# Sixteen heads on TensorE: norms, denominators, expansions, features and fold moved to column groups, row groups and quadrants of the array

**Profile.** The page is one execution under the profiler, slowest core; times in us unless marked ns, Lnnn a source line. Parts: engine busy times, 40 slices in busy tenths (PEclk is TensorE's granted clock), DMA queues, the critical chain, the costliest instruction groups (busy, mean ns, idle before and its releaser), DMA issues.

```text
span 778.1 us, 9817 instructions; the slowest of 8 cores (775.8 to 778.1 us)
## 1 busy us (share of the span) xinstructions
PE 754.2 (97%) x3856; PEld 344.9 (44%) x3856; DVE 266.1 (34%) x322; ACT 211.2 (27%) x293; POOL 24.4 (3%) x34
## 2 busy tenths in 40 slices
PE   3889999999999999999999999999999999999997
PEld 1345555554433344444444444444444444444443
DVE  2445545234446689822301302203103103013013
ACT  1234435344555533332031030130120220220210
POOL 4000000000000000000000000000000000000000
PEclk9899999999999999999999999999999999999999
DMA  8998003094300033330024150033420051603014
GB/s 115 152 165 118 1 1 109 9 179 140 109 1 1 1 55 56 54 55 1 1 40 68 17 92 1 1 54 55 61 48 0 1 80 29 108 38 153 28 55 162
DMA packets 30219, 46.88 MB, mean 60 GB/s; under 512 B 1488, under 2 KB 17872, under 8 KB 30176
## 3 DMA queue, kind: packets, MB, share of 16 engines
q0 software_dynamic: 23280, 29.46, 25.4%
q1 hardware_dynamic: 6896, 16.80, 6.0%
HBM read 67.33 MB, written 8.39 MB: 97 GB/s over the span
## 4 chain that ended last, share of the span: by engine, by line
PE 92%; DMA 5%; DVE 1%; POOL 1%; issue 1%; ACT 0%; DVEq 0%; ACTq 0%; POOLq 0%
PE PA L170 30%; PE PB L170 21%; PE PD L170 20%; PE PC L170 17%; DMA xst<-xT 5%; PE PB L349 1%; PE PC L312 1%; PE PC L259 1%; DVE M_bf L768 0%; PE PB L323 0%; ACT q_c L554 0%; POOL wk_bf L955 0%; POOL wv_bf L955 0%; POOL xst L955 0%; DVE u L695 0%
## 5 line engine op out<-in xcount | busy, mean ns | idle before, releaser
L170 PE MATMUL PB<-u,qt_sb 128*128 128x512 bf16 x512 | 115.7, 379 | 0.0
L170 PE MATMUL PA<-u,qt_sb 128*128 128x512 bf16 x512 | 115.7, 379 | 0.0
L170 PE MATMUL PC<-wq_bf,qt_sb 128*128 128x512 bf16 x512 | 115.7, 379 | 0.0
L170 PE MATMUL PD<-wq_bf,qt_sb 128*128 128x512 bf16 x512 | 115.7, 379 | 0.0
L682 ACT ACTIVATE wq_bf<-PB,b_sb 128x1024 bf16<-128x1024 f32 x32 | 35.6, 1113 | 265.9 <-PE PB L170 265.9
L942 DVE TENSOR_TENSOR x_sb<-x_sb,PC 128x1024 f32<-128x1024 f32 x24 | 29.3, 1222 | 200.1 <-PE PC L170 200.1
L170 PEld LDWEIGHTS PB<-u,qt_sb 128*128 128x128 bf16 x512 | 50.2, 98 | 60.3
L170 PEld LDWEIGHTS PA<-u,qt_sb 128*128 128x128 bf16 x512 | 50.2, 98 | 60.3
L170 PEld LDWEIGHTS PD<-wq_bf,qt_sb 128*128 128x128 bf16 x512 | 50.0, 98 | 60.5
L170 PEld LDWEIGHTS PC<-wq_bf,qt_sb 128*128 128x128 bf16 x512 | 50.0, 98 | 60.5
L170 PE MATMUL PA<-u,wk_bf 128*128 128x512 bf16 x256 | 59.9, 392 | 4.1 <-DVE u L845 4.1
(11 more groups left out here) (97 smaller groups left out, 531.7 us busy)
## 6 DMA issues: line engine op xcount, KB each, us to landing
qt_sb<-w POOLq DMA_DIRECT2D x16, 1024.0 KB, 10.2
x_sb<-xT SPq DMA_DIRECT2D x4, 2048.0 KB, 10.6
outT<-ostg SPq DMA_DIRECT2D x16, 512.0 KB, 2.7
xst<-xT POOLq DMA_DIRECT2D x3, 1024.0 KB, 30.5
wk_bf<-wqkvT POOLq DMA_DIRECT2D x2, 1024.0 KB, 19.4
wv_bf<-wqkvT POOLq DMA_DIRECT2D x2, 1024.0 KB, 32.7
wq_bf<-wqkvT POOLq DMA_DIRECT2D x1, 2048.0 KB, 43.9
woutT_bf<-woutT POOLq DMA_DIRECT2D x1, 2048.0 KB, 16.9
```

The costliest lines, as they stand in the source:

```text
L170: return t.matmul(out, lhsT, rhs, start=k == 0, stop=k == n - 1)
```

**Old kernel.**

| | before |
|---|---|
| median of 3 runs | 779.77 us (778.42 to 780.6) |
| the profiled execution: its time / its span | 780.45 / 778.1 us |
| PE busy | 754.2 us (97%), 3856 matmuls |
| VectorE, ScalarE busy | 266.1 us (34%), 211.2 us (27%) |
| chain that ended last | PE 92%, DMA 5% |
| mean granted clock, the eight cores | 0.994 to 0.996 |
| mean weight load of 128x128 | 98 ns |

**Reference program.**

```python
def _feature_map(x, rf):
    proj = einsum('bhnd,fd->bhnf', x, rf) / sqrt(64)
    return exp(proj - norm(x, axis=-1, keepdims=True))

q_prime, k_prime = _feature_map(q, rf), _feature_map(k, rf)
kv = einsum('bhnf,bhnd->bhfd', k_prime, v)
normalizer = einsum('bhnf,bhf->bhn', q_prime, k_prime.sum(axis=2))
out = einsum('bhnf,bhfd->bhnd', q_prime, kv) / (normalizer[..., None] + 1e-06)
x = x + out @ w_out.T + b_out          # q, k, v come from layernorm(x)
x = x + ffn(layernorm(x))              # relu, 1024 -> 4096 -> 1024
```

**Patch.** Queries' norms and denominators: 4 groups of 32 output rows, each written by a group of 32 columns of the array, with 2 accumulating matmuls a group in place of 8 into one group. The expansion reads 32 rows, from another row group for each of four successive blocks. Features of two blocks are made by four 64x64 matmuls, one for each quadrant of the array; in odd blocks the two heads of the pair come out swapped, which the key features, the key sums and the key-value sums follow. The fold does the same with two blocks. ScalarE takes the two exponentials of a pair of blocks one behind the other; the norm and reciprocal steps work on 128 partitions where they worked on 16. The constants loaded by DMA grow: `rf2` from 128x128 to 128x256, `expf` from 16x1024 to 128x1024, and `obq` (128x128) is new.

```diff
 def query_norms(c):
...
     for j in range(8):
-        i = mm(D0[0:16, :], obkb[:, 16 * j:16 * (j + 1)], blk(sqb, j), j, 8)
+        a, g = divmod(j, 4)
+        o = 64 * (j % 2) + 32 * a
+        i = mm(D0[32 * g:32 * g + 32, :], obqb[:, o:o + 32], blk(sqb, j), a, 2)

 def query_features(c, p):        # now called for even p alone
     n = 8 * c + p
-    t.wait_ge(S["act_q"], n + 1)
-    if n >= 2:
-        t.wait_ge(S["act_qt"], n - 1)
+    t.wait_ge(S["act_q"], n + 2)
+    if n > 0:
+        t.wait_ge(S["act_qt"], n)
     else:
         t.wait_ge(S["dve_kpre"], 4 * NC1)
-    t.matmul(PROJ[p % 2], rf2b[:], blk(q_c, p), start=True,
-             stop=True).then_inc(S["pe_qp"], 1)
+    for k in range(2):
+        for a in range(2):
+            rows = slice(64 * a, 64 * a + 64)
+            to = slice(64 * (a ^ k), 64 * (a ^ k) + 64)
+            i = t.matmul(PROJ[k][to, :], rf2b[rows, rows], blk(q_c, p + k)[rows, :],
+                         start=True, stop=True)
+    i.then_inc(S["pe_qp"], 2)

-def fold(p):
+def fold(n):
+    p, r = n - n % 2, n % 2
...
-    for r in range(2):
-        i = t.matmul(EXP[r], kvb[:, p * 128:(p + 1) * 128],
-                     wob[:, p * D + r * 512:p * D + (r + 1) * 512], start=True, stop=True)
+    for k in range(2):
+        for a in range(2):
+            rows = slice(64 * a, 64 * a + 64)
+            to = slice(64 * (a ^ k), 64 * (a ^ k) + 64)
+            c0 = (p + k) * 128 + 64 * (a ^ k)
+            i = t.matmul(EXP[k][to, :], kvb[rows, c0:c0 + 64],
+                         wob[rows, (p + k) * D + r * 512:(p + k) * D + (r + 1) * 512],
+                         start=True, stop=True)
     i.then_inc(S["pe_m"], 1)

 def denom(c):                    # on TensorE
...
     for p in range(8):
-        i = mm(D1[0:16, :], scols[:, 16 * p:16 * (p + 1)], piece(qt, c, p), p, 8)
+        a, g = divmod(p, 4)
+        i = mm(D1[32 * g:32 * g + 32, :], scols[:, 32 * p:32 * (p + 1)],
+               piece(qt, c, p), a, 2)

 def expand(c, p):
...
-    t.matmul(EXP[p % 2], expfb[:, p * 128:(p + 1) * 128], rRb[c % 2][:], start=True,
-             stop=True).then_inc(S["pe_ex"], 1)
+    rows = slice(32 * (p % 4), 32 * (p % 4) + 32)
+    t.matmul(EXP[p % 2], expfb[rows, p * 128:(p + 1) * 128], rRb[c % 2][rows, :],
+             start=True, stop=True).then_inc(S["pe_ex"], 1)

 # ScalarE, slots 1 to 4
-            if 1 <= sl <= 4:
+            if 1 <= sl <= 4 and j % 2 == 0:
                 query_exp(sl - 1, j)
+                query_exp(sl - 1, j + 1)

 # DMA queue, ahead of the value weights and the second chunk of x
             load(obkb[:], obk, "d_obk")
+            load(obqb[:], obq_h, "d_obq")
             load(rf2b[:], rf2, "d_rf")
```

More of the change, by code:

```diff
@@ L34 @@
             "dve_x2", "dve_l2q", "dve_l2m", "dve_l2v", "dve_l2s", "dve_u2", "dve_acc", "dve_o")
-DMA_SEMS = ("d_bias", "d_x0a", "d_x0b", "d_wka", "d_wkb", "d_obk", "d_rf", "d_wva", "d_wvb", "d_x1", "d_x2",
+DMA_SEMS = ("d_bias", "d_x0a", "d_x0b", "d_wka", "d_wkb", "d_obk", "d_obq", "d_rf", "d_wva", "d_wvb", "d_x1", "d_x2",
             "d_x3", "d_expf", "d_wq", "d_wo", "d_xr0", "d_xr1", "d_xr2", "d_xr3", "d_w1a", "d_w1b",
@@ L47, in build_nc @@
     w2 = nc.dram_tensor("w2", [INTER, D], F32, kind="ExternalInput").ap()
-    rf2 = nc.dram_tensor("rf2", [128, 128], F32, kind="ExternalInput").ap()
+    rf2 = nc.dram_tensor("rf2", [128, 256], F32, kind="ExternalInput").ap()
     obk = nc.dram_tensor("obk", [128, 128], F32, kind="ExternalInput").ap()
-    expf_h = nc.dram_tensor("expf", [16, 1024], F32, kind="ExternalInput").ap()
+    expf_h = nc.dram_tensor("expf", [128, 1024], F32, kind="ExternalInput").ap()
+    obq_h = nc.dram_tensor("obq", [128, 128], F32, kind="ExternalInput").ap()
     bout_h = nc.dram_tensor("bout", [128, 8], F32, kind="ExternalInput").ap()
@@ L73, in build_nc @@
         b2s = sbuf("b2_sb", [128, 8], F32)
-        rf2b = sbuf("rf2_bf", [128, 128], BF16)
+        rf2b = sbuf("rf2_bf", [128, 256], BF16)
         obkb = sbuf("obk_bf", [128, 128], BF16)
@@ L77, in build_nc @@
         onec = sbuf("onec_bf", [128, 8], BF16)
-        expfb = sbuf("expf_bf", [16, 1024], BF16)
+        expfb = sbuf("expf_bf", [128, 1024], BF16)
+        obqb = sbuf("obq_bf", [128, 128], BF16)
         kvs = sbuf("KV_sb", [128, 1024], F32)
@@ L81, in build_nc @@
         ssb = sbuf("s_sb", [128, 8], F32)
-        scols = sbuf("s_cols", [128, 144], BF16)
+        scols = sbuf("s_cols", [128, 256], BF16)
         nrmk = sbuf("nrmk", [128, 64], F32)
@@ L88, in build_nc @@
         msq = sbuf("msq", [128, C1], F32)
[L89 to L93, removed]
+        nq = sbuf("nq", [128, C1], F32)
+        rE = [sbuf(f"rE{i}", [128, C1], F32) for i in range(2)]
+        rD = sbuf("rD", [128, C1], F32)
+        rR = sbuf("rR", [128, C1], F32)
+        rRb = [sbuf(f"rRb{i}", [128, C1], BF16) for i in range(2)]
         U = sbuf("u", [128, 8 * T], BF16)
@@ L260, in key_features @@
                                  k_c[:, p * C1 + s4 * 128:p * C1 + (s4 + 1) * 128],
-                                 rf2b[:], start=True, stop=True)
+                                 rf2b[:, 128 * (p % 2):128 * (p % 2) + 128], start=True, stop=True)
                 i.then_inc(S["pe_kp"], 1)
@@ L300, in query_norms @@
                     t.wait_ge(S["act_e1"], c)
+                else:
+                    t.wait_ge(S["d_obq"], 16)
                 for j in range(8):
-                    i = mm(D0[0:16, :], obkb[:, 16 * j:16 * (j + 1)], blk(sqb, j), j, 8)
+                    a, g = divmod(j, 4)
+                    o = 64 * (j % 2) + 32 * a
+                    i = mm(D0[32 * g:32 * g + 32, :], obqb[:, o:o + 32], blk(sqb, j), a, 2)
                 i.then_inc(S["pe_nq"], 1)
@@ L306, in query_features @@
                 n = 8 * c + p
-                t.wait_ge(S["act_q"], n + 1)
-                if n >= 2:
-                    t.wait_ge(S["act_qt"], n - 1)
+                t.wait_ge(S["act_q"], n + 2)
+                if n > 0:
+                    t.wait_ge(S["act_qt"], n)
                 else:
                     t.wait_ge(S["dve_kpre"], 4 * NC1)
-                t.matmul(PROJ[p % 2], rf2b[:], blk(q_c, p), start=True,
-                         stop=True).then_inc(S["pe_qp"], 1)
-            def fold(p):
-                if p == 0:
-                    t.wait_ge(S["act_kvb"], 2)
+                for k in range(2):
[7 more added lines that the diff above has]
+                p, r = n - n % 2, n % 2
+                if n == 0:
+                    t.wait_ge(S["act_kvb"], 4)
                     t.wait_ge(S["d_wo"], 16)
                 else:
-                    t.wait_ge(S["dve_m"], p)
-                for r in range(2):
-                    i = t.matmul(EXP[r], kvb[:, p * 128:(p + 1) * 128],
-                                 wob[:, p * D + r * 512:p * D + (r + 1) * 512], start=True, stop=True)
+                    t.wait_ge(S["dve_m"], n)
+                for k in range(2):
[6 more added lines that the diff above has]
+                                     start=True, stop=True)
                 i.then_inc(S["pe_m"], 1)
@@ L328, in denom @@
                 if c == 0:
-                    t.wait_ge(S["act_sc"], 2)
+                    t.wait_ge(S["act_sc"], 4)
                     t.wait_ge(S["dve_ssb"], NC1)
@@ L463, in pe_prog @@
                 for j in range(8):
-                    if 1 <= s <= 4:
+                    if 1 <= s <= 4 and j % 2 == 0:
                         query_features(s - 1, j)
@@ L564, in query_norm @@
                     s.wait_ge(S["pe_nq"], c + 1)
-                    s.activation(out=nq[:], in_=D0[0:16, :], func=AF.Ln).then_inc(S["act_e1"], 1)
+                    s.activation(out=nq[:], in_=D0, func=AF.Ln).then_inc(S["act_e1"], 1)
                 elif step == 1:
@@ L568, in query_norm @@
                     s.activation(out=nq[:], in_=nq[:], func=AF.Exp,
-                                 scale=cst[0:16, 4:5]).then_inc(S["act_e2"], 1)
+                                 scale=cst[:, 4:5]).then_inc(S["act_e2"], 1)
                 else:
@@ L574, in query_norm @@
                     s.activation(out=rE[c % 2][:], in_=nq[:], func=AF.Exp,
-                                 bias=cst[0:16, 3:4]).then_inc(S["act_e3"], 1)
+                                 bias=cst[:, 3:4]).then_inc(S["act_e3"], 1)
             def recip_copy(c):
@@ L647, in act_prog @@
                         s.wait_ge(S["dve_ssb"], NC1)
[L648 to L651, removed]
+                        s.wait_ge(S["dve_zero"], 1)
+                        sc_v = scols.ap().rearrange("p (k g n m a) -> p k g n m a", k=2, g=4, n=8,
+                                                    m=2)
+                        kb = kvb.ap().rearrange("p (g k c) -> p g k c", k=2, c=128)
+                        ks = kvs.ap().rearrange("p (g k c) -> p g k c", k=2, c=128)
                         for a in range(2):
                             rows = slice(64 * a, 64 * a + 64)
[L654 to L657, removed]
```

(43 more changed lines are left out.)

**After the run.** New time over old: 0.9847, so faster.

The changed kernel takes 768.12 us (median of 4 runs, 767.17 to 768.5) against 780.18 us for the kernel before beside it: 0.9847 of its time, 95% interval 0.9827 to 0.9867, or 12.1 us less. The forecast was 766 us, 760 to 774.

A forecast was written before the change was run, and what follows sets the result against it. TensorE, 97% busy, bounds the stretch changed. Savings of 9 us (norms, denominators), 2 (features), 3.5 (expansions) and 1 (fold), less 0.5 to 1 at the start and perhaps another microsecond for VectorE: some 14 us, 766 us, range 760 to 774.

The forecast's parts named there:

- Norms and denominators: On TensorE, two rounds in place of eight matmuls: about 1.1 us saved, eight times, 9 us.
- The charge of 0.33 us: Each round of matmuls in disjoint groups costs one stream of 0.23 us and one exposed weight load of 0.10 us.
- Features: On TensorE, 16 pairs of feature matmuls go from 0.46 to 0.33 us, saving 2 us.
- fold: The fold takes 4.8 us with its waits; eight rounds of 0.33 us plus waits save 1 us.
- Expansions: On TensorE, 16 pairs of expansions each lose one stream of 0.23 us, saving 3.5 us.
- hold back a microsecond: VectorE, nearly full in the output slots, may hold back another microsecond.
- The start: Larger constants ahead of the second chunk of x, for which TensorE already waited 2.14 us: 0.5 to 1 us lost.
- The strongest rival: Groups do not overlap; 32 more feature and 16 more fold matmuls add 11 us: 791 us; slower overall 0.08.

**Why the prediction was right, and which of its terms were not.**

The forecast was 766 us and 14 us saved; 768.12 us and 12.1 us were measured, inside the range. Its main mechanism is shown, not only argued: matmuls in disjoint column groups run at once, and that is the main cause of the gain. With all eight norms and all eight denominators written by one group of columns, same shapes and same count, the kernel took 778.27 us against 779.27 for the kernel before; the eight slots (from the last key sums, on TensorE, to the first matmuls of the FFN) grew by 10.1 us of the 11.65 that they had lost. With the norms and denominators alone in column groups and everything else in the full array it took 766.64 us against 779.27, no less gain than the whole change; there an expansion over all 128 rows, with a weight that is zero outside the rows of its block, replaces the row groups, and by difference some 2.3 us of that gain are its own.

- **Norms and denominators, 9 us forecast: 10.1 measured.** The charge of 0.33 us for each of two rounds (one stream and one exposed weight load) was too dear: the load is exposed once where the shape of the matmuls changes, not once a round. Eight denominators take 0.44 us from start to start, two streams and nothing more; eight norms ahead of a projection 0.54 us, which holds the change back to the full array.
- **Features 2 us and fold 1 us forecast: 0.8 together.** This step failed. The forecast priced the small batch, and rightly (0.33 us for a pair, 0.34 measured), but not its neighbour. These matmuls were 128x128 like the projections around them. As quadrants a pair of feature blocks takes 0.34 us in place of 0.43, but the projection ahead now takes 1.83 us in place of 1.73, and nothing is left where the pair stands between two projections. With features and fold put back into the full array the kernel took 768.51 us against 779.27, and the slots grew by 0.83 us. The Trainium skill, "TensorEngine Tiling (Array Packing)", section "Key Properties", says that changing the tiling mode drains the engine. The trace agrees that the change costs time, about 0.1 us going in and 0.1 us coming out. That is the length of one weight load, which the trace shows no longer hidden there: the first load of a quadrant pair starts with the pair, that of a full-array pair 0.22 us ahead of it. No run separates a drain from this load. Norms, denominators and 16-row expansions had paid this already (1.82 us for the projection ahead of them), so for them the overlap was clear gain. The fold was misread besides: its 4.8 us are busy time, in which overlapping matmuls count twice, and its 0.7 us of waits come on top. From start to start its eight pairs took 0.43 us each in the kernel before, 3.5 us in all.
- **Expansions, 3.5 us forecast: about 0.7**, what is left of 11.65 after the two lines above. This step failed too, and by more. (Sixteen streams of 0.23 us would have been 3.7 us; at the forecast's own 0.33 us a pair, 3.2.) The overlap is there, 0.32 to 0.42 us a pair where nothing else holds it up, in place of 0.53. But in two of the four slots that hold expansions the pairs wait for VectorE's normalisations and take up to 0.82 us. With all expansions in one row group the slots grew by only 1.4 us, comparing cores that took slot 0 alike. With one exponential a step, as before, in place of two ahead of the query copy, they shrank by 0.6 us: the new order of ScalarE costs that much of what the row groups give, and most of the waiting was left. The forecast did name VectorE as the one that could hold back a microsecond, but in the output slots, where its busy share was highest (0.86 to 0.88 in the kernel before); it bit in the query slots, where the chain of copy, square and normalisation sits inside one step.
- **The start, 0.5 to 1 us forecast lost: nothing lost.** The larger constants stand ahead of the second chunk of x, yet the slots begin at a median of 170.33 us against 171.01, and between 169.90 and 170.85 in the kernels that were tried, all of which carry those constants. On the slowest core TensorE waited 1.33 us for that chunk in place of 2.14, and 0.83 to 2.03 us in the kernels that were tried. Why the one profiled execution of the kernel before was 0.7 us later stays open. It carries little of the gain: the differences of the slots alone (11.65 us for the whole change, 1.5 with one column group, 10.8 with full features, 12.6 with columns alone) come within 0.5 us of the measured ones (12.1, 1.0, 10.8, 12.6).

That the saving came out within 2 us of the forecast is in part luck. Quadrants and expansions together were forecast 5 us too high; norms and denominators came out 1 us higher than forecast, and the 1.5 to 2 us charged for the start and for VectorE were either not lost or are already in what the expansions fell short by.

The strongest rival, groups that do not overlap at all and 791 us, is refuted by every small batch in the trace.

**What to carry to other kernels.**

Packing small matmuls into groups of the array pays where the batch has already left the full-array shape and is long: eight 16-row matmuls became two rounds, 1.73 us down to 0.44. Where the matmuls still fill the array by way of a zero-padded weight, and only one stream is to be saved, compare start to start over the batch and the projection ahead of it, because the two shape changes, in and out, cost about what a stream costs (0.1 us each here, and 0.22 for a stream). And follow the consumer: a batch that ends earlier only moves the wait when the bank it needs is freed by a chain on other engines.

**What the runs showed of the hardware.**

Four column groups of 32, each with all 128 contraction rows and its own moving data, overlap almost perfectly: 0.44 us for eight 512-column matmuls against 1.73, a factor of 3.9. The Trainium skill, "TensorE: Matmul & The Clock Gate", section "Measured speedup vs the span model", has 2.38 for three column tiles; the batch here with its way back to the full array (0.54 to 0.55 us against 1.82) gives 3.3 to 3.4.

Four quadrants overlap although two of them, with different rows and different columns of the array, write the two halves of the same PSUM bank: 0.34 us for four matmuls of 512 columns.

A shorter contraction by itself saves nothing: a pair of expansions with 128 rows, most of them zeros in the weight, takes 0.43 us from start to start and leaves the projection ahead at 1.73; with 16 rows it took 0.53 and 1.82.
